# An early-fusion transformer layer on one core: reordered slots, prologue and tail, and an experts' product that gives token rows

### Which function is being tuned?

```python
tok = einsum('bnd,de->bne', patchify(x, 16), W) + b
h = layernorm(concat([cls, tok]) + pos) * gamma + beta
h = concat([h, txt])                         # 32 x 69 x 256
q, k, v = (norm(h) @ W_ for W_ in (Wq, Wk, Wv))      # 16 heads of 64
p = softmax(q @ k.T / 8 + position_bias)
h = h + (p @ v) @ Wo
n = norm(h)
logits = n @ gate_w                          # 8 experts, the best 2 count
w = softmax(top2(logits))
s = silu(n @ Wu[e]) * (n @ Wv[e])            # width 64 per expert
h = h + sum over the 2 chosen e of w[e] * (s @ Wo[e])
```

### Which lines change?

- The experts' last product: `down` takes the token columns as the stationary side, as `tail` did, and gives token rows: two tiles in one bank (24 matmuls), the third in the next (12). DVE reads them with the residual added, in slot 7 and slot 0. `yback` and ACT's copies to `aT` are gone.
- Rows for the norms: POOL keeps only the power. DVE works out a shift (−mean x power, `shift_of`) at the head of slot 2 (residual) and slot 4 (front) and writes one tile there (the third residual tile, the text rows); ACT writes the others by Identity activations at the heads of its slots 2 and 4.
- ACT's exponential comes behind K's copy (behind the second `xf` in slot 5), ahead of `PT`; the high parts 2 and 3 of slot 7 come behind the exponential. POOL's low part 2 moves behind the subtraction.
- On DVE, all `u` products of a slot and the slot's weight piece come ahead of the exponential's sum; the second `mix` goes into the first list of slot 6.
- Prologue: the two position tiles, the table's two tensors and the gate weights are issued by SP instead of ACT; the class rows are split into three steps around the first token rows; all low parts of pieces are DVE's; piece 3 is loaded into `xt[1]`; pieces 4 and 5 are split one slot later; POOL adds the bias of the first positions before its first power.
- Tail: `wT` goes ahead of the last `u`, `v`; the gate's exponential and the rank chain come earlier; DVE makes three of the four low parts; `keep_clock` is used at two more places there (8 and 4 transposes) and one in the prologue (8), where the counts 16 and 40 become 22 and 36.

The core of the diff:

```diff
 slot_jobs
-        0: ([("yback", k - 1, 0), ("yback", k - 1, 1)] + qk + [("wob", k, 0)], [("wob", k, 1)] + v),
+        0: (qk + [("wob", k, 0)], [("wob", k, 1)] + v),
...
-        6: (qk[:1] + [("wT", k, 0)] + qk[1:] + [("mix", k, 0)],
-            [("mix", k, 1)] + v[:1] + [("mix", k, 2)] + v[1:] + [("mix", k, 3)]),
+        6: (qk[:1] + [("wT", k, 0)] + qk[1:] + [("mix", k, 0), ("mix", k, 1)],
+            v[:1] + [("mix", k, 2)] + v[1:] + [("mix", k, 3)]),
...
-        lo_at = {(-1, 6): [3, 4], (-1, 7): [5], **later}
+        lo_at = {(-1, 6): [3], (-1, 7): [4], (0, 0): [5, 6], **{k: v for k, v in later.items() if k != (0, 0)}}
...
 sync
             sp.dma_start(xt[0][:], xp[0]).then_inc(x_loaded[0], 16)
             sp.dma_start(Wtok[:, 3:6, :], wtok[:, 3:6, :]).then_inc(wtok_loaded, 16)
+            sp.dma_start(pos_of[0], posx[0:P, :]).then_inc(pos_loaded[0], 16)
             sp.dma_start(xt[1][:], xp[1]).then_inc(x_loaded[1], 16)
+            sp.dma_start(pos_of[1], posx[P % NPATCH:P % NPATCH + P, :]).then_inc(pos_loaded[1], 16)
+            sp.dma_start(onehot_sb, onehot).then_inc(table_consts, 16)
+            sp.dma_start(table_sb, table).then_inc(table_consts, 16)
             load_text(0)
...
 tensor
                 elif kind == "down":
...
-                    for f in range(FT):
-                        if i == 0:
-                            pe.wait_ge(s_lo, g * FT + f + 1)
-                        mm = three(ps[:, 0:COLS], [w[:, f, P * i:P * i + P] for w in Wdown], [x[:, f, :] for x in sT],
-                                   f == 0, f == FT - 1)
-                elif kind == "yback":
...
                     for t in ((0, 1), (2,))[i]:
+                        rows, at = slice(RT * t, RT * t + RT), D * (t % 2)
+                        for f in range(FT):
+                            if t == 0:
+                                pe.wait_ge(s_lo, g * FT + f + 1)
+                            hi, lo = (x[:, f, rows] for x in sT)
+                            pe.matmul(ps[0:RT, at:at + D], hi, Wdown[0][:, f, :], start=(f == 0), stop=False)
+                            pe.matmul(ps[0:RT, at:at + D], hi, Wdown[1][:, f, :], start=False, stop=False)
+                            mm = pe.matmul(ps[0:RT, at:at + D], lo, Wdown[0][:, f, :], start=False, stop=(f == FT - 1))
...
 scalar, in the loop over slots
+                    if back and n == 2:
+                        rows_back(b - 1, (0, 1)).then_inc(ln_out["back"], 1)
+                    if front and n == 4:
+                        rows_front(b + 1, b + 2)
                     if alive(m):
                         act.wait_ge(ctx_done, m + 1)
                         act.copy(ctxT[0][:, m % PAIRS, :], psC[:, 0, 0:COLS]).then_inc(ctx_hi, 1)
                     waiting = alive(m + 2)
                     for j in first:
                         dense(*j)
-                        if waiting and (j[0], j[2]) in (("wob", 0), ("u", 0), ("u", 2), ("xf", 1)):
+                        if waiting and (j[0] == "k" or (j[0], j[2]) == ("xf", 1)):
                             exp(m + 2)
                             waiting = False
+                    if waiting:
+                        exp(m + 2)
+                    if back and n == 7:
+                        high_part(b - 1, 2)
+                        high_part(b - 1, 3)
                     if alive(m + 1):
                         act.wait_ge(probsT_done, m + 2)
                         at_least(act, ctx_done, m + 1)
                         act.copy(PT[:], psT[0:S, :, 0:COLS]).then_inc(probsT_ready, 1)
-                    if waiting:
-                        exp(m + 2)
...
 vector
+            def shift_of(kind, g):
+                w, n = ln[kind], P if kind == "front" else RT
+                dve.wait_ge(ln_rstd[kind], g + 1)
+                dve.scalar_tensor_tensor(w["nm"][0:n, :], w["mv"][0:n, :, 0], -1.0, w["rs"][0:n, :],
+                                         ALU.mult, ALU.mult).then_inc(ln_shift[kind], 1)
...
                     first, second = slot_jobs(b, n)
+                    before_sum = first + [j for j in second if j[0] == "u"]
+                    behind_sum = [j for j in second if j[0] != "u"]
+                    if back and n == 2:
+                        shift_of("back", b - 1)
+                        rows_back(b - 1, 2).then_inc(ln_out["back"], 1)
+                    if front and n == 4:
+                        shift_of("front", b + 1)
+                        rows_text()
                     if alive(m + 2):
...
+                    for j in before_sum[len(first):]:
+                        dense(*j)
+                    for i in lo_at.get((b, n), ()):
+                        piece(i)
                     if alive(m + 2):
                         dve.wait_ge(exp_done, m + 3)
                         dve.tensor_reduce(sm[m % 2][:], prob[m % 2][:], AX.X, ALU.add).then_inc(sum_ready, 1)
...
-                    for i in lo_at.get((b, n), ()):
-                        piece(i)
...
 gpsimd, in the loop over slots
-                    if back and n == 7:
-                        low_part(b - 1, 2)
                     if alive(m + 2):
                         pool.wait_ge(max_ready, m + 3)
...
                     if back and n == 7:
+                        low_part(b - 1, 2)
                         low_part(b - 1, 3)
...
                     if back and n == 1:
                         power("back", b - 1)
-                        normalise_back(b - 1)
                     if front and n == 3:
                         power("front", b + 1)
-                        normalise_front(b + 1, tiles)
```

More of the change, by code:

```diff
@@ L339, in load_res @@
                     for i in range(2):
-                        job = Job("yback", g - 2, i)
+                        job = Job("down", g - 2, i)
                         sp.wait_ge(taken[job.bank], job.before + 1)
@@ L345, in store_out @@
                 for i in range(2):
-                    job = Job("yback", g, i)
+                    job = Job("down", g, i)
                     sp.wait_ge(taken[job.bank], job.before + 1)
@@ L650, in piece @@
             def piece(i):
-                act.wait_ge(piece_loaded[i % STAGES], 16 * (i // STAGES + 1))
+                act.wait_ge(piece_loaded[i % (STAGES + 1)], 16 * (i // (STAGES + 1) + 1))
                 act.copy(pieces[i][1], staged(i)).then_inc(piece_hi, 1)
             def dense(kind, g, i):
-                if kind in ("tok", "wob", "aback", "mix", "yback"):
+                if kind in ("tok", "wob", "aback", "mix", "down"):
                     return
@@ L678, in dense @@
                     act.copy(wo_part[:, i, :], ps[:, 0:COLS]).then_inc(taken[job.bank], 1)
-                elif kind == "down":
-                    act.copy(aT[:, i, :], ps[:, 0:COLS]).then_inc(taken[job.bank], 1)
                 elif kind == "logit":
@@ L743, in _ @@
             piece(2)
[L744 to L746 removed]
+            rows_front(0, 1)
             dense("xf", 0, 0)
@@ L749, in _ @@
             for b in BODIES:
-                back = 0 <= b - 1 < GROUPS
+                back, front = 0 <= b - 1 < GROUPS, b + 1 < GROUPS
                 for n in SLOTS_OF[b]:
@@ L824, in dense @@
                     dve.tensor_tensor(aT[:, i, :], ps[:, 0:COLS], wo_part[:, i, :], ALU.add).then_inc(free, 1)
-                elif kind in ("aback", "yback"):
+                elif kind in ("aback", "down"):
                     tiles = slice(0, 2) if i == 0 else slice(2, TILES)
@@ L1022, in _ @@
             tok_stats(1)
+            cls_normal_rows()
             tok_gamma_rows(1)
-            w = ln["front"]
-            dve.wait_ge(text_loaded, 16)
-            dve.bn_stats(w["st"][:, 2, :], text[:])
             dve.wait_ge(tok_final, 1)
@@ L1029, in _ @@
             tok_beta_rows(1)
+            dve.wait_ge(text_loaded, 16)
+            dve.bn_stats(w["st"][:, 2, :], text[:])
             dve.wait_ge(tok_final, 2)
@@ L1050, in _ @@
             dense("xf", 0, 1)
+            piece(1)
+            piece(2)
             dve.wait_ge(masks_made, 4)
@@ L1053, in _ @@
                 back, front = 0 <= b - 1 < GROUPS, b + 1 < GROUPS
-                tiles = (0, 1) if b < 0 else (b + 2,) if b + 2 < XTILES else ()
+                tile = b + 2
                 for n in SLOTS_OF[b]:
@@ L1073, in _ @@
                     if front and n == 2:
-                        for t in tiles:
-                            tok_stats(t)
-                    for j in first:
+                        tok_stats(tile)
+                    for j in before_sum[:len(first)]:
                         dense(*j)
                     if front and n == 2:
-                        for t in tiles:
-                            tok_gamma_rows(t)
-                            tok_beta_rows(t)
+                        tok_gamma_rows(tile)
+                        tok_beta_rows(tile)
                     if back and n == 3:
@@ L1097, in _ @@
                     if front and n == 3:
```

(9 more changed lines are left out.)

228 lines of the change are left out of this document (105 added, 123 removed).

### Where does the old version spend its time?

How to read it: one execution, slowest core, us unless ns; L and a number is a source line. 1 busy time by engine, 2 the same in 40 slices (tenths; PEclk the granted TensorE clock), 3 DMA queues, 4 the chain that set the end, 5 groups by cost and what they waited for, 6 DMA issues and landing times.

```text
span 623.7 us, 13812 instructions
## 1 busy us (share of the span) xinstructions
PE 560.3 (90%) x5478; PEld 516.8 (83%) x5478; DVE 322.4 (52%) x781; ACT 285.9 (46%) x679; POOL 270.1 (43%) x277
## 2 busy tenths in 40 slices
PE   8498889899998999989998999989998999979985
PEld 6387788789898879889898988979797998969884
DVE  2646656755355543565345553655446543536344
ACT  2146556545434544446433554445444454435322
POOL 3533634653425633544426534346426534344212
PEclk8779889989798988989798897989799997979788
DMA  7353121100011000200011000200010000100000
GB/s 242 52 177 115 44 62 60 35 19 1 1 47 43 11 1 11 69 12 10 1 46 43 11 2 1 79 9 11 2 29 21 6 2 1 38 1 1 2 19 18
DMA packets 15217, 21.12 MB, mean 34 GB/s; under 512 B 2432, under 2 KB 11538, under 8 KB 15122
## 3 DMA queue, kind: packets, MB, share of 16 engines
q1 hardware_dynamic: 14238, 19.36, 10.7%
q10 hardware_dynamic: 916, 0.88, 0.6%
HBM read 16.16 MB, written 5.13 MB: 34 GB/s over the span
## 4 chain that ended last, share of the span: by engine, by line
PE 64%; DVE 12%; POOL 9%; issue 6%; ACT 5%; DMA 1%; DVEq 1%; ACTq 1%; POOLq 0%
PE psD L417 15%; PE psD L418 12%; PE psD L419 12%; PE psS L529 6%; PE psC L551 5%; POOL xn L1123 4%; PE psT L539 4%; PE psD L461 2%; DVE sm L1092 2%; POOL prob L1201 2%; ACT prob L704 2%; DMA pos_rows<-posx 1%; DVE prob L1064 1%; DVE mx L1069 1%; ACT V L674 1%
## 5 line engine op out<-in xcount | busy, mean ns | idle before, releaser
L1214 POOL TENSOR_TENSOR prob<-prob,rc 69x552 f32<-69x552 f32 x64 | 72.3, 1130 | 179.6 <-DVE rc L1094 179.6
L417 PE MATMUL psD<-XT_hi,Wqkv_hi 128*128 128x276 f32 x384 | 134.5, 350 | 16.4 <-DVE act_f L843 8.2
L418 PE MATMUL psD<-XT_lo,Wqkv_hi 128*128 128x276 f32 x384 | 121.3, 316 | 0.0
L419 PE MATMUL psD<-XT_hi,Wqkv_lo 128*128 128x276 f32 x384 | 121.1, 315 | 0.0
L1201 POOL TENSOR_TENSOR prob<-prob,mx 69x552 f32<-69x552 f32 x64 | 70.9, 1108 | 111.6 <-DVE mx L1069 111.6
L417 PEld LDWEIGHTS psD<-XT_hi,Wqkv_hi 128*128 128x128 f32 x384 | 81.2, 211 | 25.6 <-DVE act_f L843 9.4
L418 PEld LDWEIGHTS psD<-XT_lo,Wqkv_hi 128*128 128x128 f32 x384 | 82.4, 215 | 0.0
L419 PEld LDWEIGHTS psD<-XT_hi,Wqkv_lo 128*128 128x128 f32 x384 | 82.2, 214 | 0.0
L1092 DVE TENSOR_REDUCE sm<-prob 69x8 f32<-69x552 f32 x64 | 46.1, 720 | 61.5 <-ACT prob L704 61.4
L1064 DVE TENSOR_TENSOR prob<-psS,bias 69x552 f32<-69x552 f32 x64 | 46.5, 726 | 58.9 <-PE psS L529 58.9
L551 PE MATMUL psC<-PT,V 69*64 69x69 f32 x1024 | 49.9, 244 | 9.0 <-ACT V L674 8.9
(11 more groups left out here) (209 smaller groups left out, 1211.2 us busy)
## 6 DMA issues: line engine op xcount, KB each, us to landing
xt<-xp SPq DMA_DIRECT2D x9, 384.0 KB, 3.1
stage<-wqkv SPq DMA_DIRECT2D x6, 384.0 KB, 4.7
out<-act_f SPq DMA_DIRECT2D x7, 276.0 KB
h_res<-h SPq DMA_DIRECT2D x4, 276.0 KB
xt<-h SPq DMA_DIRECT2D x4, 276.0 KB
text<-txt SPq DMA_DIRECT2D x8, 128.0 KB, 2.1
h<-txt SPq DMA_DIRECT2D x8, 128.0 KB
pos_rows<-posx SPq DMA_DIRECT2D x7, 128.0 KB, 2.4
```

Source lines behind the costliest of these rows:

```text
L417: pe.matmul(out_ap, w[0], x[0], start=first, stop=False)
L418: pe.matmul(out_ap, w[0], x[1], start=False, stop=False)
L419: return pe.matmul(out_ap, w[1], x[0], start=False, stop=last)
L1214: pool.tensor_tensor(pr[:], pr[:], rc[m % 2][:].unsqueeze(2).to_broadcast((S, 2 * GB, S)), ALU.mult).then_inc(probs_ready, 1)
```

### How fast was the old version?

| what | value |
|---|---|
| runs | 626.13, 626.78, 628.97 us, median 626.78 |
| profiled execution, own time | 625.87 us |
| its span in the profile | 623.7 us |
| PE busy, share of the span | 560.3 us, 90% |
| DVE, ACT, POOL busy | 322.4, 285.9, 270.1 us |
| mean granted clock of PE | 0.909 of 2.4 GHz |
| instructions | 13812 |

### Faster or slower?

The edit saved 5.9% of the run time.

The changed kernel takes **590.12 us** (median, 589.03 to 592.04), the kernel before 627.52 in the same comparison: ratio 0.9407, 95% interval 0.9371 to 0.9443. The forecast was 586.7 in a range of 574 to 607. The profiled execution took 589.03 us, its span 587.3; the span of before was 623.7, so 36.4 us went, where the sum had 40.1.

The account below looks back on a forecast made before the run. TensorE, busy 90% of the span, was held back by some 4.6 us of idle time and 5.0 us of low clock per group. Terms summed to −40.1 us, from 625.87 to 585.8; median forecast 586.7 us, range 574 to 607.

Parts of the forecast that it names:

- The last product: Slots 7 and 0 of a group: slot 0 −0.95 us; slot 7 +1.2 of matmuls and +0.9 of new waits.
- Slot 7's clock: Slot 7 of a group: 3.0 us of low clock goes if slot 6's stall goes.
- Slot 4's price: Slot 4: VectorE's head waits for GpSimd's power, so TensorE waits for u's reader: +1.4 us per group (bounds 0, +3).
- Group 0: Early low parts lengthen the exponential loop: 0.95 us in each of eight slots, slot 4's head 0.8; +8.4 us (+4, +14).
- Body 1: Last three weight pieces in slots 0 to 2: late sum delays statistics and rows; about +0.3 us (−4, +5).
- Prologue: Before body 0: first xf product at 23.4 instead of 27.61, first slots +1.3 us; −5.5 us (−7.5, −3).
- Body 7: No front work there: slot 0 −0.95, slot 2 −2, slot 3 −2.6, slot 6 −0.5; −6.0 us (−8, −3).
- Tail: Behind the last down: wT's 1.1 us wait and 2.4 us of clock saved; −3.5 us (−5, −1).
- A: Slot 4's new stall lowers the clock, a loss like slot 7's 3.0 us in six groups: 605 us; chance 0.13.
- B: Stalls in slots 2, 4 and 7 each lower the clock by 3.0 us, group 0 at upper bound: 647 us; chance 0.04.
- C: Exponential behind K's copy only waits for GpSimd's subtraction; slot 2 keeps its idle, slot 3 its clock: 606 us; chance 0.10.
- D: Other work covers slot 4's head, which costs nothing, and group 0 costs half: 575 us; chance 0.08.

Follow-up runs that it names:

- the run at 581 us: Changed kernel with slot 4's front shift and text rows behind addition and maximum, ScalarE's token rows behind the copy of the transposed probabilities: 581.08 us, ratio 0.9276.
- the two runs that brought it back: Changed kernel with the exponential's old place and VectorE's old reading order: 603.09 us; the same plus old last product, without eight tail identity transposes: 606.07 us.
- the GpSimd run: Changed kernel with GpSimd writing the main loop's normalised rows again in slots 1 and 3, instead of VectorE and ScalarE in slots 2 and 4: 616.75 us, ratio 0.9838.

### Why the prediction came out as it did

In the full groups the mechanism was the one forecast. The stages that run once missed in both directions, and the total is closer than its terms.

- **Slots.** Forecast 8.1, 5.8, 8.9, 9.3, 6.5, 9.6; measured 7.83, 5.57, 8.93, 9.46, 6.40, 9.86. A group lost 6.81 us against 6.75. The five full ones lost 35.4 against 33.8; 0.9 of the difference is one group that took 72.30 us before, where slot 3 ran at 0.73. The rows at slot heads carry about half: alone they bring 3.7 us per group, and without them a group takes 68.3 in place of 64.6, though part of that is slot 4's new wait. The early exponential and reading carry the other 3.4 together.
- **The last product** was forecast at −0.95 + 1.2 + 0.9; it is −1.20 and +1.26. Slot 7's wait for the low parts was mis-sized (0.9; the list has 0.3).
- **Slot 7's clock** was mis-sized too. (1 − PEclk) x length gave 3.0 us. The row with the old product has 8.30 us of TensorE work at full clock, the same 87 or 88 instructions that took 10.47 at 0.71: 2.2 us. In slot 3 the same formula came out (1.7 us; TensorE was busy for 10.61 us and now is for 8.93). Why it misses in slot 7 was not tested; that the slot's two errors nearly cancelled is luck.
- **Slot 4's price** (+1.4) measured +1.58, and the chain was the one named: with the head moved it falls by 1.24. So the change pays here for a wait that it could avoid, as the run at 581 us shows.
- **Group 0** (+8.4) measured +6.5. The loop of 7.2 us was 7.12, in slots 2 and 3. But the term charged 0.95 us to each of eight slots, and that is not what happened. Before, slots 0, 4, 6 and 7 took 4.7 to 4.9 us and were not on the loop; slot 4 then grew by 4.5 us, while slots 3 and 5 shrank by 0.7 and 2.0. That the sum came within 1.9 us is partly luck.
- **Body 1** (+0.3) is the term that missed: +2.8. Slots 0, 1 and 3 were to save 1 us together and cost 1.4; slot 1 alone took 11.29 us in place of 8.01. The prediction charged the low part's wait to slot 2 only. But in slots 0 and 1 the readers of the second list, wob's second half and the token product, stand behind the late sum. TensorE waits 1.6 us for the first in slot 1 and 3.3 us for the second in slot 2, and in this execution slot 1 ran at 0.85. With the low parts late, slot 1 takes 8.00 us.
- **Prologue** (−5.5) is −3.0 in the profile. The xf product came sooner than forecast (21.4 against 23.4), but the prediction followed the five more issues only to the text and the pieces, not to the bias load behind them. In the eleven other profiles with the same order on SyncE's queue body 0 starts between 40.9 and 46.1 us, in ten of them by 42.7, so part of this miss is spread from run to run. How far the start of the kernel before spreads is not known, as it has one profile.
- **Body 7** (−6.0) measured −4.2: slot 2 there still waits 1.6 us for V, and slot 3's clock is 0.84, so that slot 3 gave 0.7 us and not 2.6. In the twelve other profiles of changed kernels this slot took 10.4 to 13.5 us, never the 8.9 of a full group. **Last product** 0: −0.1. **Tail** (−3.5): −2.9.
- **Rivals.** A and B need a lower clock behind slot 4, and in the full groups PEclk is 1.00 there. C's sentence on the exponential is half true: alone it gains nothing, yet slot 2 lost its wait through the rows. D did not hold, as slot 4 and group 0 paid 1.58 and 6.5 us. One sign of being wrong did show, though only in body 7: the wait for V of 1.6 us in slot 2.

The sum of the misses: 2.5 each in prologue and body 1, 1.8 in body 7 and 0.6 in the tail against 1.9 in group 0 and 1.6 in the full groups. Some 3.7 us are left of it, the distance from 40.1 to 36.4. Misses of 7.4 us on one side met 3.6 on the other, so the closeness of the total is luck in part.

The Trainium skill (TensorE: Matmul & The Clock Gate, section "A second HAM failure mode: psum-queue depth-cycling") holds that frequent micro-idles between groups of matmuls make the clock swing. The rows agree in part for the mix reader's 1.4 us: in the two runs that brought it back, slot 7 had 0.65 to 0.84 behind it in eleven of twelve bodies, and 1.00 in one. They do not for u's reader: 0.9 us in every full group of the changed kernel, at 1.00.

### What carries over to other kernels?

Undo parts together as well as one by one: here two edits that free the same buffer looked worthless alone, and the wait returned only when both were gone. When an instruction is moved ahead in an engine's order, list everything behind it up to the next wait of TensorE, in the stages with one-time work too; the low parts cost some 12 us in group 0 and body 1, which run once, a third of what the whole change gained. Put an instruction that waits for another engine behind the work that is ready, as the shift of slot 4 shows with its 1.24 us per body.

### What did the runs show of the hardware that was not expected?

Length alone does not tell which wait lowers the clock. Behind 1.4 us in slot 6 it fell in eleven of twelve bodies. Behind 1.5 us for V in slot 2 of the GpSimd run it stayed at 1.00 in four full groups of five. In slot 1 of body 1 the same wait of 1.6 us left it at 0.85 in some runs and at 1.00 in others (11.3 or 9.7 us). Behind 1.6 us for V in slot 2 of body 7, slot 3 took 10.4 us at 0.84 in four profiles, 11.6 us at 0.74 in one and 13.5 us at 0.62 in three.

GpSimd and VectorE can slow each other where they overlap, and not always the same one. In the changed kernel a subtraction of GpSimd took 2.11 us beside a low part that kept its 0.95, against 1.11 alone:

```profile
45.50 2.11 POOL L1217 TENSOR_TENSOR prob<-prob,mx 69x552 f32<-69x552 f32 x1 [0.64 <-DVE mx L1112]
```

With the low parts late, both grew in one place: GpSimd's multiplication took 1.72 us, and of the two low parts beside it the first took 0.90 us and the second 1.56. The Trainium skill (GPSIMD Engine Reference, section "Key points") has this contention for VectorE instructions with two SBUF inputs, as a low part has, and the trace agrees (2.11 and 1.72 against 1.11 us).
